# Row statistics, loads and stores moved across the stage borders of a two-layer transformer kernel

### What does this kernel compute?

```python
x = L0_attn_x                                                     # (4, 1024, 128) float32
x = x + 0.5 * _L0_ffn_ref(_layernorm(x), w_gate, w_up, w_down)    # blockwise FP4 of activations and weights
x = x + _L0_attn_ref(_layernorm(x), ...)                          # 16 heads of 8, rope; layer norm once more inside; then 128-512-128
x = x + 0.5 * _L0_ffn_ref(_layernorm(x), w_gate, w_up, w_down)
x = x + 0.5 * _L1_ffn_ref(_layernorm(x), ...)                     # one matrix, with a low-rank term
x = x + _L1_attn_ref(_layernorm(x), ...)                          # causal, 16 heads of 40
x = x + 0.5 * _L1_ffn_ref(_layernorm(x), ...)
```

### Which lines change?

The constants, the input, the feed-forward's weights and the first row statistics become one block. The input is loaded by ScalarE's queue, a semaphore for each batch, and the weights by SyncE's from the start (only the padded rows are cleared). VectorE takes the moments of batches 0 and 1 before it quantizes the weights, those of batch 2 while TensorE turns them, and those of batch 3 between small copies. Each FP4 feed-forward takes the next stage's statistics of batches 0 to 2 between its last chunk's quantization and its last addition; the clearing of semaphores and the barrier behind the feed-forward go. The preparations no longer wait for their last stores at the block's end: the attention's SyncE and ScalarE wait for them, before the first things that could write over the parts. The first loads of operands get semaphores of their own, and some tiles are allocated in another order.

```diff
+            def begin_vector(self, dve):            # Statistics
+                self.moments(dve, 0)
+                self.moments(dve, 1)
+                self.offset(dve, 0)
+                self.moments(dve, 2)
+                self.offset(dve, 1)
+            def begin_powers(self, pool):
+                for b in range(3):
+                    self.power(pool, b)
+            def begin_vector(self, dve):            # TwiceNormalized(Statistics)
+                self.moments(dve, 0)
+                self.moments(dve, 1)
+                self.second_moments(dve, 0)
+                self.moments(dve, 2)
+                self.second_offset(dve, 0)
+            def begin_powers(self, pool):
+                self.power(pool, 0)
+                self.second_power(pool, 0)
+                self.power(pool, 1)
+                self.power(pool, 2)
...
             with nc.Block() as block:               # the opening
+                @block.scalar
+                def _(act):
+                    for b in range(B):
+                        act.dma_start(xs[:, b * TB:(b + 1) * TB, :],
+                                      t["x"][b].rearrange("(t p) d -> p t d", p=P)).then_inc(x_in[b], 16)
...
                 @block.vector
                 def _(dve):
-                    nc.vector.memset(w4[:], 0.0).then_inc(w4_clear, 1)
+                    for k in range(2):
+                        c = (k * NF + NF - 1) * D
+                        nc.vector.memset(w4[FI - (NF - 1) * P:P, c:c + D], 0.0).then_inc(w4_clear, 1)
+                    for b in range(2):
+                        dve.wait_ge(x_in[b], 16)
+                        rows.moments(dve, b)
                     dve.wait_ge(w4_loaded, 16 * 7)
+                    dve.wait_ge(w4_clear, 2)
                     quantize(Chain(dve, w4_chain), w4[:], w4_u[:], w4_e[:], w4_max[:], w4_inv[:], NW // FB)
+                    dve.wait_ge(x_in[2], 16)
+                    rows.moments(dve, 2)
+                    rows.offset(dve, 0)
+                    rows.offset(dve, 1)
                     dve.wait_ge(w4_turned, 1)
...
-            if not rows_known:
-                layer_stats(xs, LN_EPS)
...
                             end_h(c)                # the FP4 feed-forward
+                        dve.wait_ge(x_added, NC - 1)
+                        next_rows.begin_vector(dve)
                         add(NC - 1)
                         dve.wait_ge(x_added, NC)
+                    @block.gpsimd
+                    def _(pool):
+                        next_rows.begin_powers(pool)
...
+            def parts_landed(self, e):              # Operands
+                for s in range(PAIRS):
+                    e.wait_ge(self.parts_out[s], self.stores[s] * 16)
...
-                    for s in range(PAIRS):          # SyncE, end of a preparation
-                        stores = sum(len(units[n][1]["rows"]) for n in cut[2 * s::2 * PAIRS])
-                        sp.wait_ge(parts_out[s], stores * 16)
...
             def vector(self, dve, n):               # FirstPrepare
+                rows = self.rows
                 if n == 0:
-                    self.rows.moments(dve, 0)
-                    self.rows.moments(dve, 1)
-                    self.second_moments(dve, 0)
-                    self.second_moments(dve, 1)
-                    self.second_offset(dve, 0)
-                    self.rows.moments(dve, 2)
-                    self.second_offset(dve, 1)
-                    self.second_moments(dve, 2)
-                    self.rows.moments(dve, 3)
+                    rows.second_moments(dve, 1)
+                    rows.second_moments(dve, 2)
+                    rows.moments(dve, 3)
+                    rows.second_offset(dve, 1)
                     dve.wait_ge(self.weights_in, 16 * len(self.loads))
...
+                                if i == 0:          # attention: SyncE; the same on ScalarE before its first exponential
+                                    ops.parts_landed(sp)
```

More of the change, by code:

```diff
@@ L172, in phase @@
             return f"p{phase_no[0]}_"
[L175 to L209, removed]
         class Statistics:
@@ L244, in offset @@
                                                ALU.mult, ALU.mult).then_inc(self.shift_ready, 1)
[L246 to L302, removed]
@@ new lines, in begin_vector, with __init__, second_moments, second_power @@
+            def begin_vector(self, dve):
[7 more added lines that the diff above has]
+                    self.power(pool, b)
+        class TwiceNormalized(Statistics):
+            def __init__(self, name, src):
+                super().__init__(name, src)
+                self.second_chain = sem(name + "_second_chain")
+                self.second_variance = sem(name + "_second_variance")
+                self.second_power_done = sem(name + "_second_power_done")
+                self.second_ready = sem(name + "_second_ready")
+            def second_moments(self, dve, b):
+                c = slice(b * TB, (b + 1) * TB)
+                self.offset(dve, b)
+                nc.vector.tensor_tensor(rstd2[:, c], rstd[:, c], rstd[:, c], ALU.mult).then_inc(self.second_chain, 1)
+                dve.wait_ge(self.second_chain, 2 * b + 1)
+                nc.vector.tensor_tensor(rstd2[:, c], rstd2[:, c], moments[:, c, 1], ALU.mult).then_inc(self.second_chain, 1)
+                dve.wait_ge(self.second_chain, 2 * b + 2)
+                nc.vector.tensor_scalar(var_eps[:, c], rstd2[:, c], LN_EPS, None, ALU.add).then_inc(self.second_variance, 1)
+            def second_power(self, pool, b):
+                c = slice(b * TB, (b + 1) * TB)
+                pool.wait_ge(self.second_variance, b + 1)
+                nc.gpsimd.tensor_tensor(rstd2[:, c], var_eps[:, c], minus_half[:, c],
+                                        ALU.pow).then_inc(self.second_power_done, 1)
+            def second_offset(self, dve, b):
+                c = slice(b * TB, (b + 1) * TB)
+                dve.wait_ge(self.second_power_done, b + 1)
+                dve.wait_ge(self.shift_ready, b + 1)
+                nc.vector.tensor_tensor(shift2[:, c], shift[:, c], rstd2[:, c], ALU.mult).then_inc(self.second_ready, 1)
+                dve.wait_ge(self.second_ready, 2 * b + 1)
+                nc.vector.tensor_tensor(rstd2[:, c], rstd[:, c], rstd2[:, c], ALU.mult).then_inc(self.second_ready, 1)
+            def begin_vector(self, dve):
[9 more added lines that the diff above has]
+                self.power(pool, 2)
@@ L346, in build @@
             lora_2 = lb("lora_2", [50, D])
+            x_in = [sem(f"x_in{b}") for b in range(B)]
+            ones_out = sem("ones_out")
+            ones_set = sem("ones_set")
+            value_ones_set = sem("value_ones_set")
+            iota_done = sem("iota_done")
+            const_done = sem("const_done")
+            negative_done = sem("negative_done")
+            rows = Statistics("opening_rows", xs)
             w4_clear = sem("w4_clear")
@@ L358, in build @@
             with nc.Block() as block:
+                @block.scalar
[3 more added lines that the diff above has]
+                                      t["x"][b].rearrange("(t p) d -> p t d", p=P)).then_inc(x_in[b], 16)
+                    for b in range(B):
+                        act.wait_ge(x_in[b], 16)
                 @block.sync
                 def _(sp):
-                    sp.wait_ge(w4_clear, 1)
+                    sp.dma_start(w4[:, 2 * NF * D:NW], t["w_down"]).then_inc(w4_loaded, 16)
                     for k, name in enumerate(("w_gate", "w_up")):
                         for f in range(NF):
-                            rows = min(P, FI - f * P)
+                            rows_f = min(P, FI - f * P)
                             c = (k * NF + f) * D
-                            sp.dma_start(w4[0:rows, c:c + D], t[name][f * P:f * P + rows, :]).then_inc(w4_loaded, 16)
-                    sp.dma_start(w4[:, 2 * NF * D:NW], t["w_down"]).then_inc(w4_loaded, 16)
+                            if rows_f < P:
+                                sp.wait_ge(w4_clear, 2)
+                            sp.dma_start(w4[0:rows_f, c:c + D],
+                                         t[name][f * P:f * P + rows_f, :]).then_inc(w4_loaded, 16)
+                    sp.dma_start(lora_b[:], t["lora_b"]).then_inc(lora_b_in, 16)
                     for dst, name in ((lora_w, "lora_W_t"), (lora_down_t, "lora_down_t"), (lora_up_t, "lora_up_t"),
@@ L376, in _ @@
                     sp.wait_ge(lora_b_out, 32)
+                    sp.wait_ge(ones_out, 16)
                 @block.gpsimd
                 def _(pool):
+                    nc.gpsimd.memset(ident[:], 0.0).then_inc(iota_done, 1)
+                    nc.gpsimd.memset(mask_kq[:], 0.0).then_inc(iota_done, 1)
+                    nc.gpsimd.memset(mask_qk[:], 0.0).then_inc(iota_done, 1)
+                    nc.gpsimd.memset(minus_half[:], -0.5).then_inc(iota_done, 1)
```

(105 more changed lines are left out.)

69 lines of the change are left out of this document (31 added, 38 removed).

### What does the profiler show before the change?

The page is one execution under the profiler, slowest core; times in us unless marked ns, Lnnn a source line. Parts: engine busy times, 40 slices in busy tenths (PEclk is TensorE's granted clock), DMA queues, the critical chain, the costliest instruction groups (busy, mean ns, idle before and its releaser), DMA issues. The chain is left out here.

```text
span 2168.7 us, 31924 instructions
## 1 busy us (share of the span) xinstructions
PE 1859.5 (86%) x11023; PEld 814.1 (38%) x11023; DVE 1569.0 (72%) x2699; ACT 1330.7 (61%) x2731; POOL 190.3 (9%) x426
## 2 busy tenths in 40 slices
PE   0675769999999999988667579997999999999995
PEld 0454412222222222235445463332344444444453
DVE  5896778999999999962399546676666666666652
ACT  0452627888888888875444345774565656565652
POOL 3000800000000000010000120001000000000010
PEclk9787868999999999998877768997999999999996
DMA  1000330101101101000000103864243333334301
GB/s 52 1 0 18 78 96 18 36 21 30 36 21 31 35 21 44 7 6 13 1 1 0 37 1 117 270 238 124 83 122 98 118 105 116 113 105 126 102 16 51
DMA packets 61510, 135.86 MB, mean 63 GB/s; under 512 B 15149, under 2 KB 27782, under 8 KB 53658
## 3 DMA queue, kind: packets, MB, share of 16 engines
q1 hardware_dynamic: 58694, 132.99, 20.5%
q10 hardware_dynamic: 2656, 0.85, 0.2%
HBM read 88.42 MB, written 45.38 MB: 62 GB/s over the span
## 5 line engine op out<-in xcount | busy, mean ns | idle before, releaser
L1929 ACT ACTIVATE p_probs<-banks 128x512 f32<-128x512 f32 (+3 forms) x1792 | 876.5, 553 | 339.3 <-PE banks L1820 329.2
L1882 DVE TENSOR_REDUCE p_rowmax<-banks 128x1 f32<-128x1024 f32 x512 | 602.7, 1220 | 52.7 <-PE banks L1796 40.2
L1886 DVE CUSTOM_DVE_ANT_0 p_masked_scores<-banks,p_unmasked 128x896 f32<-128x896 f32 (+7 forms) x512 | 381.2, 757 | 215.1 <-issue 184.6
L1838 PE MATMUL banks<-p_probs,p_v 128*32 128x512 f32 (+3 forms) x3584 | 434.7, 561 | 5.9 <-ACT p_outs L1897 5.2
L1820 PE MATMUL banks<-second_q,second_k 120*128 120x512 bf16 (+7 forms) x1056 | 247.6, 329 | 3.9 <-ACT p_probs L1929 3.7
L1820 PE MATMUL banks<-first_q,first_k 51*128 51x512 bf16 x704 | 236.6, 386 | 5.5 <-ACT p_probs L1929 4.1
L1796 PE MATMUL banks<-first_k,first_q 48*128 48x512 bf16 x704 | 220.0, 404 | 16.5 <-PEq L798 10.7
L1820 PE MATMUL banks<-p_q,p_k 51*128 51x512 bf16 (+8 forms) x800 | 221.1, 348 | 0.1
L1796 PE MATMUL banks<-second_k,second_q 120*128 120x512 bf16 (+3 forms) x528 | 148.9, 341 | 17.1 <-DVE p_maxes L1886 9.7
L1796 PE MATMUL banks<-p_k,p_q 48*128 48x512 bf16 (+4 forms) x560 | 158.7, 357 | 1.7 <-DVE p_maxes L1886 1.2
L1820 PEld LDWEIGHTS banks<-first_q,first_k 51*128 51x128 bf16 x704 | 65.1, 94 | 218.2 <-ACT p_probs L1929 167.3
(11 more groups left out here) (223 smaller groups left out, 2313.8 us busy)
## 6 DMA issues: line engine op xcount, KB each, us to landing
second_q<-second_q_parts SPq DMA_DIRECT2D x66, 320.0 KB
second_k<-second_k_parts SPq DMA_DIRECT2D x66, 320.0 KB
second_k_parts<-p_parts SPq DMA_DIRECT2D x16, 768.0 KB, 5.1
second_q_parts<-p_parts SPq DMA_DIRECT2D x16, 768.0 KB, 3.5
p_q<-second_q_parts SPq DMA_DIRECT2D x30, 320.0 KB
p_k<-second_k_parts SPq DMA_DIRECT2D x30, 320.0 KB
attention_out<-p_outs SPq DMA_DIRECT2D x256, 18.0 KB
first_k_parts<-p_parts SPq DMA_DIRECT2D x16, 192.0 KB, 3.2
```

The source lines that it names most:

```text
L1838: last = nc.tensor.matmul(big[32 * j:32 * j + 32, OUT, c0:BANK], vs[g % SLOTS][:, kt, j, :], probs[:, n % PROBS, j, c0:BANK], start=(kt == ...
L1882: nc.vector.tensor_reduce(rowmax[:, x, at:at + 1], src[:, 0:w], AX.X, ALU.max, negate=True).then_inc(found, FOUND)
L1886: nc.vector.tensor_tensor_reduce(masked_scores[:, find_no(i, n) % FIND_SLOTS, 0:w], src[:, 0:w], unmasked[:, S - w:S], 1.0, NEG, ALU.add, ...
L1929: nc.scalar.activation(probs[:, n % PROBS, heads[u % HG], c0:BANK], big[:, score_bank(slot), c0:BANK], ACT.Exp, scale=scale).then_inc(exp_ ...
```

### What were the times without the change?

| what | us |
|---|---|
| time, median of 3 runs | 2172.01 |
| the profiled execution's own time | 2170.52 |
| its span | 2168.7 |
| first feed-forward begins on ScalarE (table load) | 47.75 |
| first feed-forward: VectorE's last addition ends | 209.89 |
| preparation of the first attention: ScalarE's last copy of parts ends | 283.74 |
| first attention begins | 293.75 |
| second feed-forward: VectorE's last addition ends | 1223.65 |
| preparation of the second attention: last issue of stores ends | 1487.46 |
| second attention begins | 1490.58 |

### What was expected?

Five borders between stages, where every engine stands still for small work or transfers before a barrier, were taken to cost time directly: 15.5 + 5.5 + 5 + 3 + 2.7 = 31.7 us off, to about 2140.5 us, expected 2134 to 2148.

### Did it help?

The kernel now needs 1.5% less time.

The changed kernel takes 2140.38 us (median of 4 runs, 2135.22 to 2141.66) against 2172.38 us before (median of 4, 2170.56 to 2173.1). The ratio is 0.9849, with a 95% interval of 0.9832 to 0.9867: 32.0 us, or 1.5%, faster. The profiled execution took 2141.66 us with a span of 2139.9 us; the mean granted clock of TensorE is 0.912, as it was.

The account below looks back on a forecast made before the run.

Parts of the forecast that it names:

- Opening: Start to first feed-forward: quantization begins near 11 us, feed-forward near 32 instead of 47.75; 15.5 us off, less if input lands late.
- Stores: Ends of both preparations: only the stores' landing goes, 3 us before the first attention, about 2.7 before the second; SyncE's issues stay.
- The waits that replace it: In the attentions, in front of the first exponential: they lie long after the stores' landing.
- Statistics: Ends of both feed-forwards: VectorE's 7.60 us idle just about holds three batches of moments; 5.5 and 5 us off.
- GpSimd's powers: Feed-forward ends: they end a little behind VectorE's last addition and hold the block by 1 to 2 us.
- the first layer's term: End of the first feed-forward: 5.5 us off; ScalarE had normalized 9.8 us behind the last addition.
- the weights of the preparation: First layer's preparation: its own weights, no longer hidden behind statistics, then hold the next step; no separate size given.
- In the second layer 5 us: End of the second feed-forward: 5 us off; ScalarE had normalized 6.1 us behind the last addition.
- The rival: Attentions, shifted against the clock's throttle, get a granted clock below 0.912, eating all gain, ending at 2180 us; slower: 0.02.

### Why was the prediction right, and where its terms were off?

The forecast was 2140.5 us, and the measured median is 2140.38 us. The main cause is the merged opening: the first feed-forward's first normalization comes at 32.60 instead of 49.05 us, 16.45 of the 28.9 us by which the two profiled executions differ. With the old opening put back alone, that normalization came at 49.35 us and the kernel took 2154.43 us, about 14 us more than the changed kernel. The rest is the landing of the stores (5.4 us in the trace) and what changed at the ends of the two feed-forwards (5.6 us): the statistics, the barriers that went, and a fill on GpSimd that the change drops.

**Opening: right.** The forecast had the quantization of the weights begin near 11 us and the feed-forward near 32; the trace has 10.54 and 31.31 us. It gave 15.5 us; 16.45 were measured. Of these, 6.56 us come from the quantization's earlier begin, and the rest from the statistics that no longer stand behind it.

**Stores: right.** Only the landing should go, 3 and 2.7 us, while SyncE's issues stay. From the last issue to the attention it is 0.45 and 0.44 us instead of 3.17 and 3.16. Waiting for the landing again brought 3.16 and 3.18 us back. The waits that replace it, in front of the first exponential, cost nothing that the timeline shows.

**Statistics: the border came out as forecast, but less of it was worth anything.** As forecast, VectorE's 7.6 us of waiting just hold three batches of moments (the last addition moved by 0.6 us in the first layer and not in the second), and GpSimd's powers hold the block 1.6 and 1.0 us longer. The step that failed is the size of the first layer's term: 5.5 us were taken, and the stretch to the attention shrank by 2.2 us beside the store's part. The forecast named the weights of the preparation as the next thing to hold it, but reckoned them too cheap. Their loads begin at 196.27 us, with the block, and ScalarE idles 5.98 us, until 205.4 us, for the last to land, so that of 7.3 us at the normalization 3.5 us are left at the next copy. With these loads moved into the feed-forward alone, the copy came 3.9 us earlier behind the normalization and the attention 3.3 us earlier behind the quantization; the kernel took 2133.0 us beside 2138.85, with intervals that overlap.

Even the 2.2 us are mostly not the statistics'. With the statistics alone put back into the preparations, the first layer's stretch was 0.4 us shorter than in the changed kernel in one trace, and 2.25 us longer than in the changed kernel beside it in another; in the latter, TensorE's last matmuls in front of the border took 5.06 instead of 2.94 us, a delay that early statistics hide (in the changed kernel the normalization came 10.8 us behind the quantization with fast and with slow matmuls alike). Of the 2.2 us, 0.6 us is the barrier that went (the normalization came 17.53 instead of 18.09 us behind the quantization with the statistics put back). Another 1.8 to 2.0 us came off between the first copy out of the banks and the attention, with the statistics in their old place. In this preparation the change drops a fill of the tile of values on GpSimd (3.94 us), beside which two of VectorE's operations had taken 2.84 and 2.75 instead of 0.17 us. The forecast's terms did not have this fill, and no run puts it back alone, so its share stays open. Early statistics bring the next copy 2.9 us forward against late ones, and lose 3.3 us again from there to the attention (67.33 against 64.02 us). Two causes are possible: VectorE's order, in which small operations of the statistics now stand between the first values and the second rope (214.76 to 215.59 us), and TensorE's speed (the 16 matmuls of the first values took 3.04 us against 1.95). No run separates them.

In the second layer 5 us were forecast and 3.4 measured: 4.7 us at the border, of which 1.5 went again in the preparation. TensorE's granted clock over its first 60 us was 0.60 instead of 0.67, but that is not shown to be the cause: at 0.66 and 0.67 the preparation took 252.0 to 255.2 us with late statistics. In a second trace of the changed kernel, beside a kernel with the statistics alone put back, the preparations were equally long, and the latter kernel was 6.6 us longer from the quantizations to the attentions, both layers together. In a pair of executions that ran apart the statistics were worth nothing. So this part is worth something between nothing and 7 us in these traces, and the forecast's 10.5 us for both layers, which included the barriers, was above all of them.

**That the sum came within 0.1 us is luck.** (2172.01 less 31.7 is 2140.3, given as about 2140.5.) The stretches that the change touches give 27.5 us of the forecast's 31.7: 1 us more in the opening, nearly 5 us less at the feed-forwards' ends. Another 1.45 us lie in feed-forwards and the first attention, whose main loops are unchanged, and 3 us between the profiled pair and the medians.

**The rival did not come.** It was that the attentions would get a lower granted clock; the mean is 0.912 in both profiled executions, the first attention takes 769.46 us before and 769.01 after, and the second 673.4 and 673.5 us. Other executions of the changed kernel had a mean of 0.915 to 0.918.

### What carries over to other kernels?

Where stages are divided by barriers, look at the border for work that depends on finished data only, and put it into the wait that the last chunk leaves on the same engine; then look at what the earlier start meets next, because a transfer that had been hidden behind the old wait becomes the new one. A wait at a block's end for stores that nobody reads soon can move to the first instruction that would write over their source. When a gain of a few microseconds has to be judged in a kernel whose executions spread by as much, cut the timeline at landmarks and compare the stretches; run the kernels to be compared beside each other. And put each part back alone: where the time does not come back, the gain belongs to something else that the change took along, as the fill on GpSimd may be here.

### What did the runs show of the hardware that was not expected?

A stage with the same code takes different times in different executions, and TensorE's busy time moves with it. The first attention took 769.46, 769.01, 766.74 and 769.15 us in four traces and 762.85 to 762.94 us in four others, with 4576 matmuls each. TensorE was busy for 735.8, 735.9, 733.6 and 735.9 us in the first four, and for 729.7 us in the other four (granted clock 0.96 against 0.97). On one chip, within one comparison, it took 762.86, 766.74 and 769.15 us. That is as much as any part of this change but the opening. The Trainium skill, page "TensorE: Matmul & The Clock Gate", section "What's actually happening", says that the chip's look at TensorE's activity runs freely and does not start with the kernel, so that the point where the clock changes moves from run to run. The spread here does not contradict that, and no run isolates it.

The same matmuls at a border also took different times: the last chunk's 24 matmuls of the first feed-forward 2.94 us in five of the eight traces, and 4.98 to 5.06 us in the other three, two of which are of kernels with early statistics and one with late.

Two VectorE operations on 128x8 elements took 2.84 and 2.75 us beside a GpSimd fill of 128x4608 elements and ended with it; without the fill each took 0.17 us.
